# Router coefficients kept expert-major in the scratch of the second and last mixture

### Which function is being tuned?

```python
def _L1_ffn_ref(x, gate_w, gate_b, w1, b1, w2, b2):
    xf = x.reshape(-1, Hh)                               # Hh = 128, F = 512, E = 8, K = 2
    gate = jax.nn.softmax(xf @ gate_w + gate_b)
    topv, topi = jax.lax.top_k(gate, K)
    topv = topv / topv.sum(-1, keepdims=True)
    combine = (jax.nn.one_hot(topi, E) * topv[..., None]).sum(1)      # token x expert
    def body(acc, p):
        w1e, b1e, w2e, b2e, ce = p
        h = jax.nn.relu(xf @ w1e + b1e)
        y = h @ w2e + b2e
        return (acc + y * ce[:, None], None)
    out, _ = jax.lax.scan(body, zeros, (w1, b1, w2, b2, combine.T))
    return out

x = x + 0.5 * _L0_ffn_ref(_layernorm(x), ...)            # first mixture (top 1 of 8), "mix1"
x = x + _L0_attn_ref(_layernorm(x), ...)                 # attention
x = x + 0.5 * _L0_ffn_ref(_layernorm(x), ...)            # first mixture again, "mix2"
x = x + 0.5 * _L1_ffn_ref(_layernorm(x), ...)            # second mixture, "ffn1"
x = x + _L1_attn_ref(_layernorm(x), ...)                 # gated delta rule
x = x + 0.5 * _L1_ffn_ref(_layernorm(x), ...)            # last mixture, "ffn2"
```

### What does the change do?

The router of these two mixtures keeps its coefficients as [partition, expert, tile] where they were [partition, tile, expert]. VectorE writes them through a rearranged view. After the transposition a row of the scratch is then (expert, tile), so that an expert's row of 16 x 128 (or 4 x 128) values is consecutive in DRAM. The load reads it as one run for each partition. The router of the first mixture (`biases`) keeps the old order.

```diff
@@ Router.__init__
-        self.coef = sb("coef", [P, T, E])
+        self.coef = sb("coef", [P, T, E] if biases else [P, E, T])
+        self.coef_flat = self.coef[:].rearrange("p a b -> p (a b)")
@@ Router.vector_second
-        v.scalar_tensor_tensor(self.coef[:], one[:], 0.5, self.each(self.top[:]), ALU.mult, ALU.mult)\
+        v.scalar_tensor_tensor(self.coef[:].rearrange("p e t -> p t e"), one[:], 0.5, self.each(self.top[:]),
+                               ALU.mult, ALU.mult)\
             .then_inc(self.coef_ready, 1)
@@ Router.tensor_coef
-        nc.tensor.transpose(self.psum[0:self.tiles * E, self.CT, 0:P], self.coef[:].rearrange("p t e -> p (t e)"),
-                            self.ident[:]).then_inc(self.ct_ready, 1)
+        nc.tensor.transpose(self.psum[0:self.tiles * E, self.CT, 0:P], self.coef_flat, self.ident[:]).then_inc(self.ct_ready, 1)
@@ second_mixture, block.sync
-                    src = coef_dram.rearrange("(t e) p -> e t p", e=E)[e:e + 1]
-                    sp.dma_start(cb[:, e % 2, :].rearrange("p (o t q) -> p o t q", o=1, q=P),
-                                 src.partition_broadcast(P)).then_inc(cb_loaded[e % 2], 16)
+                    src = coef_dram[e * ro.tiles:(e + 1) * ro.tiles].rearrange("t p -> (t p)")
+                    sp.dma_start(cb[:, e % 2, :], src.partition_broadcast(P)).then_inc(cb_loaded[e % 2], 16)
```

### What does the profiler show before the change?

The page is one execution under the profiler, slowest core; times in us unless marked ns, Lnnn a source line. Parts: engine busy times, 40 slices in busy tenths (PEclk is TensorE's granted clock), DMA queues, the critical chain, the costliest instruction groups (busy, mean ns, idle before and its releaser), DMA issues. The chain is left out here.

```text
span 893.3 us, 11412 instructions; the slowest of 8 cores (887.4 to 893.3 us)
## 1 busy us (share of the span) xinstructions
PE 661.6 (74%) x3707; PEld 517.9 (58%) x3707; DVE 591.5 (66%) x1349; ACT 459.7 (51%) x1077; POOL 281.0 (31%) x388
## 2 busy tenths in 40 slices
PE   1967799996986529999999537629713698972887
PEld 1756699995765418777778314424203586751665
DVE  3688677874597316777777758865999434534576
ACT  1364666662374408888888245428601222322775
POOL 2284000001384001111110098746478711022430
PEclk9987999999695859999999856758955556995789
DMA  3630000000000123234442000001120311006021
GB/s 84 178 73 1 1 1 1 2 1 1 3 1 1 22 42 48 43 49 48 47 47 38 1 0 0 0 2 31 44 53 12 88 27 22 2 1 188 7 57 44
DMA packets 65066, 29.28 MB, mean 33 GB/s; under 512 B 27304, under 2 KB 62064, under 8 KB 65008
## 3 DMA queue, kind: packets, MB, share of 16 engines
q1 hardware_dynamic: 58608, 26.75, 15.9%
q10 hardware_dynamic: 6400, 1.81, 1.0%
HBM read 25.06 MB, written 3.49 MB: 32 GB/s over the span
## 5 line engine op out<-in xcount | busy, mean ns | idle before, releaser
L858 DVE TENSOR_TENSOR ffn_hl<-ffn_hf,ffn_hh 128x512 fp32r<-128x512 f32 x160 | 118.6, 774 | 51.2 <-ACT ffn_hh L949 49.4
L943 ACT ACTIVATE ffn_hf<-psum,b1T 128x512 f32<-128x512 f32 x160 | 108.6, 685 | 66.8 <-PE psum L75 65.6
L75 PE MATMUL psum<-ffn_xh,ffn_w1h 128*128 128x512 f32 x160 | 68.0, 425 | 37.8 <-DVE ffn_hl L858 37.8
L949 ACT ACTIVATE ffn_hh<-ffn_hf 128x512 fp32r<-128x512 f32 x160 | 95.6, 623 | 0.0
L75 PE MATMUL psum<-ffn_xl,ffn_w1h 128*128 128x512 f32 x160 | 65.9, 412 | 0.0
L75 PE MATMUL psum<-ffn_xh,ffn_w1l 128*128 128x512 f32 x160 | 65.5, 409 | 0.0
L75 PE MATMUL psum<-ffn_hh,ffn_w2h 128*128 128x512 f32 x160 | 65.2, 408 | 0.0
L75 PE MATMUL psum<-ffn_hh,ffn_w2l 128*128 128x512 f32 x160 | 64.2, 401 | 0.0
L75 PE MATMUL psum<-ffn_hl,ffn_w2h 128*128 128x512 f32 x160 | 63.9, 399 | 0.0
L903 POOL TENSOR_TENSOR ffn_w1l<-expert_w,ffn_w1h 128x512 fp32r<-128x512 f32 x8 | 10.3, 1294 | 163.2 <-ACT ffn_w2h L934 163.2
L594 DVE TENSOR_TENSOR attn_pTl<-psum,attn_pTh 128x512 fp32r<-128x512 f32 x64 | 42.3, 684 | 28.8 <-ACT attn_pTh L685 28.8
(11 more groups left out here) (362 smaller groups left out, 1831.2 us busy)
## 6 DMA issues: line engine op xcount, KB each, us to landing
ffn_coef_rows<-coef_scratch SPq DMA_DIRECT2D x8, 1024.0 KB, 29.0
expert_w<-in_L_ffn_w_dram SPq DMA_DIRECT2D x2, 1024.0 KB, 7.8
expert_w<-in_L_ffn_w_dram SPq DMA_DIRECT2D x8, 256.0 KB, 7.6
gd_expert_w<-in_L_ffn_w_dram SPq DMA_DIRECT2D x2, 1024.0 KB, 7.9
gd_expert_w<-in_L_ffn_w_dram SPq DMA_DIRECT2D x8, 256.0 KB, 7.4
ffn_coef_rows<-coef_scratch SPq DMA_DIRECT2D x8, 256.0 KB, 4.9
X<-in_x_dram SPq DMA_DIRECT2D x4, 256.0 KB, 7.1
L_blocks<-sc_Lt SPq DMA_DIRECT2D x32, 32.0 KB, 1.7
```

Source lines behind the costliest of these rows:

```text
L75: ins = pe_nc.tensor.matmul(out, a, b, start=(start and n == 0), stop=(stop and n == 2), skip_group_check=skip)
L858: nc.vector.tensor_tensor(hl[:, n % 2, c, :], hf[:, c, :], hh[:, n % 2, c, :].bitcast(F32), ALU.subtract)\
L943: nc.scalar.activation(hf[:, c, :], psum[:, HB[c], :], ACT.Relu, bias=W.b1T[:, e * FC + c:e * FC + c + 1]).then_inc(hf_ready, 1)
L949: nc.scalar.activation(hh[:, n % 2, c, :], hf[:, c, :], ACT.Copy).then_inc(hh_ready, 1)
```

### How long did it take before?

| | |
|---|---|
| time, median of 3 runs | 896.34 us (894.7 to 896.36) |
| span of the profiled execution (slowest core, core 2) | 893.3 us |
| spans of the 8 cores | 887.4 to 893.3 us |
| PE / PEld busy | 661.6 us (74%) / 517.9 us (58%) |
| DVE / ACT / POOL busy | 591.5 us (66%) / 459.7 us (51%) / 281.0 us (31%) |
| DMA packets | 65066, of them 27304 under 512 B, 62064 under 2 KB |
| HBM read, written | 25.06 MB, 3.49 MB |

### What was predicted before the run?

It took TensorE and its feeders to bound the kernel nearly everywhere, except a stand of all engines in the second mixture. Wait 21, later loads 0.5, last mixture 2, clock 2: 25.5 us off 896.3, so 871 us, range 865 to 880.

### Did it help?

Run time went down by 3.0%.

The kernel took 869.62 us after the change against 896.35 us before, medians of four executions each; the ratio is 0.970, with a 95% interval of 0.9668 to 0.9731. The profiled execution has a span of 865.0 us (core 6) where it was 893.3 us.

A forecast was written before the change was run, and what follows sets the result against it.

The forecast's parts named there:

- The place: Second mixture: all engines stand still; VectorE's first combine waits 30.4 us for expert 0's coefficient rows, TensorE stands 27.7 us.
- The size of the new load: Second mixture, expert 0's coefficient load: lands in 6 to 9 us instead of 29.0, taking about 21 us off the wait.
- The reason for the slow load: Second mixture: a partition's 8 KB come as 16 runs of 512 B, afterwards as one run; bytes stay the same.
- The way to the other side: New load: 128 partitions reading the same 8 KB run meet in memory, 35 us, about 902 us total; chance of slower 0.02.
- Later loads: Second mixture, later experts: old loads take longer than an expert's 22 us, but TensorE hardly waits; 0.5 us counted.
- The last mixture: Last mixture: 256 KB load lands in 4.9 us, TensorE stands 4.04 us; one 2 KB run per partition gives 2 us less.
- The clock: After the stands in the second and last mixtures the clock is low; shorter stands give back perhaps 2 us.
- The transposed write: VectorE's write of the coefficients in the new order costs 0.1 us at most.

### Why was the prediction right, and where its reason failed?

The prediction said 871 us and the kernel took 869.6 us, 26.7 us less than before, where the sum had 25.5. The place and the size of the gain were foreseen from the trace; the reason given for the slow load was not the main one. The number did not suffer from this, as the new load was estimated from other fast loads and not from a price of short runs, and the change takes away both the short runs and their distance. That it took away the one that mattered was luck.

**The place: right.** It said that all engines stand still at one point of the second mixture, because VectorE's first combine waits for expert 0's coefficient rows and TensorE needs what VectorE would make next. The wait fell from 30.4 to 6.6 us, TensorE's stand from 27.7 to 3.9 us, and the stage from the store of the coefficients to the first combine from 31.3 to 7.5 us (median of 8 cores), by 23.8 us.

**The size of the new load: right, a little cautious.** It estimated 6 to 9 us, from other 1 MB and 512 KB loads, and so 21 us off the wait. The load had a median of 5.6 us on the slowest core, and 23.8 us came off, 2.8 us more than counted.

**The reason for the slow load: wrong.** The step was "What changes is the run it is read in", from 16 runs of 512 B for each partition to one of 8 KB. A scratch with longer rows kept the 16 runs of 512 B, 2048 pieces for each load as before. With the runs 4608 B apart such a load landed in 5.5 us and the kernel took 872.21 us, against 901.03 us for the kernel before beside it. With the same kernel and the runs 4096 B apart it landed in 31.5 us and the kernel took 930.51 us, one execution each. **The main cause of the gain is that an expert's runs in the scratch no longer stand exactly 4096 B apart**, and not that they became one run: leaving that distance takes the stage from 32.9 to 9.0 us, the one run takes it from 9.0 to 7.5 us. The old order is not what made the load slow: with scratch rows 132 values long it had its runs 4224 B apart and the load landed in 10.7 us against 28.4 us, while at 4096 B the new order was as slow as the old. Nor were the two loads in flight: with the second held back the first wait was still 28.6 us against 30.5 us on the same core. The Trainium skill, page "DMA: Bandwidth & Descriptors", section "Latency and other measured facts", has a row on HBM row pitch (the distance from row to row) at large powers of two, which tells of copies that fall to half their rate at pitches of megabytes and regain it by padding with 4 KB, and calls aliasing of the memory's channels an inference. The runs here agree in kind (31.5 us at 4096 B and 5.5 us at 4608 B, a factor of 5.7), at a pitch over a hundred times smaller than that row's smallest. The row also has 192 B of padding that did not help at a pitch of 4 MiB; here, at 4096 B, 128 B of padding took the load from 28.4 to 10.7 us. The same page's "Specifications" have 512 B as the least size of a transfer for full rate. The traces fit this nearly: the same 1 MB landed in 5.5 us in 512 B pieces and in 4.6 us in 8 KB pieces; no run had shorter ones.

**The way to the other side: it did not come.** The prediction feared that 128 partitions reading the same 8 KB would meet at one place of the memory and take 35 us. Reading one run for 128 partitions landed in 4.5 to 5.7 us (medians of the 8 cores). Reads that meet at one place would fit what the kernel before suffered from, but that is an inference: the runs show the distance, and no trace shows a place in the memory where they meet.

**Later loads: 0.5 us counted, none came.** The loads of the later experts took longer than an expert's 22 us before the change (median 29.0 us) and 5.6 us after it. VectorE stood for it before, 6.4 us in six waits on the slowest core and 0 to 8.0 us over the 8 cores, and not at all after. TensorE waited for VectorE's low parts 1.0 us in either kernel behind the first stand (slowest core of each), and the stretch from the first to the last combine stayed at 171.7 and 171.8 us: the wait stayed off the path.

**The last mixture: 2 us counted for the wait, 2.5 us came.** From store to first combine 7.6 us became 5.1 us. The prediction read the slowest core's 4.9 us load, while on other cores a load took up to 8.6 us and VectorE's wait for the first was up to 9.0 us.

**The clock: about 2 us counted, 1.6 us came, and it came in the last mixture.** The prediction counted it for both stands (its "first mixture's" stretch, 325 to 335 us, lies in the second mixture). In the second mixture TensorE still stands 3.9 us, and the two products behind it take 0.79 and 0.63 us where they took 0.80 and 0.63 us, so nothing is given back there. In the last mixture 6 to 12 products behind the stand took about 0.63 us before, the price at the 1.2 GHz level, against 0.39 us at 2.4 GHz. After the change six of the 8 cores had none of these. On the two others, the slowest core among them, the stand is 2.75 us and 2.21 us, the first products behind it take about 0.5 and 0.4 us, and a few products later the clock falls after all, for 7 products of about 0.63 us (granted 0.66 from 825 to 830 us on the slowest core). From the first combine to the end 41.9 us became 40.3 us; that this is the clock's share is an estimate from those products (ten of them, started every 0.43 us where it is every 0.23 us at the higher clock, are 2 us), as no run changed the clock alone.

**The transposed write: 0.1 us at most, 0.09 us measured** (0.38 us against 0.29 us).

What stays open: why a 256 KB load in the last mixture, with four runs 4096 B apart, took 12.4 us in the new order and 4.8 us in the old one. In that kernel all rows of the scratch stand at one place within 4096 B, in the kernel before only one expert's; that may be it, but no run separates it. Why runs 4224 B apart in the old order land in 10.7 us and not in 5.5 us is open too: the new order was not run at 4224 B. Other multiples of 4096 B were not tried, nor whether it matters that 128 partitions read the same addresses.

### What carries over to other kernels?

When all engines wait for a load and the DMA engines are busy only a quarter to a third of that time, compare its landing with that of another load of the same bytes, and look at the distance of its source runs as well as their length. A distance of 4096 B cost a factor of five here. A longer row in the scratch alone, two edits with the old order kept, took 16.1 of the 23.8 us off that stage (31.3 to 15.2 us); the new order with rows 4608 B apart took off 22.3 us (to 9.0 us). Making the run consecutive does it too, and a gain from that is no proof that short runs were the cause: change the distance and keep the pieces to tell.

### What did the runs show of the hardware?

- A load of 1 MB with 128 partitions reading the same 16 runs of 512 B lands, by core 3's median, in 28.4 us (old order) or 31.5 us (new) with the runs 4096 B apart, 10.7 us at 4224 B, 5.5 us at 4608 B, and 5.8 us at 528 B. Pieces, bytes and issuing queue are the same in all five.
- In the slow load of the new order at 4096 B the DMA engines are counted busy 28% of the time and move 36 GB/s while all engines wait (312 to 330 us); the busy share alone does not show the delay.
- A gap of 16 B in the SBUF buffer after every 128 values left the load in packets of 8 KB (16 pieces for each partition), while the same gap after every 512 values split it into 2 KB packets, and a gap after every 128 values in a load of 4 pieces for each partition split it into 512 B packets. To set the size of the pieces, read the packets.
- TensorE's products took 0.79 and 0.63 us right behind a stand of 3.9 us. Behind one of 2.75 us they took 0.51 and 0.39 us, and from the sixth on 0.63 us or more for 7 products (slowest core after the change); on six cores with stands of 1.6 to 2.5 us none took over 0.55 us.
